# Transposes of the next tile ahead of layer 2 in TensorE's slots

**Trace summary.** The page is one execution under the profiler, slowest core; times in us unless marked ns, Lnnn a source line. Parts: engine busy times, 40 slices in busy tenths (PEclk is TensorE's granted clock), DMA queues, the critical chain, the costliest instruction groups (busy, mean ns, idle before and its releaser), DMA issues.

```text
span 539.3 us, 9275 instructions
## 1 busy us (share of the span) xinstructions
PE 492.8 (91%) x3179; PEld 449.9 (83%) x3179; DVE 436.9 (81%) x766; ACT 389.9 (72%) x1128; POOL 249.5 (46%) x260
## 2 busy tenths in 40 slices
PE   0497989989999999998999999999999999999990
PEld 0257989879999999997888888888888888889990
DVE  3878887999998989999998998988988978449420
ACT  1576888978888969798886876867786785564430
POOL 3257632645473757746556284363571550300211
PEclk9999999999999999999999999999999999999996
DMA  3877531546254554645556255254452450100100
GB/s 102 286 206 220 152 117 54 163 137 205 95 171 157 158 196 140 237 136 158 170 177 206 69 171 186 74 194 150 131 163 96 130 150 0 41 1 1 40 21 19
DMA packets 18836, 71.17 MB, mean 132 GB/s; under 512 B 4569, under 2 KB 5753, under 8 KB 18774
## 3 DMA queue, kind: packets, MB, share of 16 engines
q0 software_dynamic: 15408, 65.75, 38.7%
q1 hardware_dynamic: 3376, 4.79, 2.8%
HBM read 64.12 MB, written 6.85 MB: 132 GB/s over the span
## 4 chain that ended last, share of the span: by engine, by line
PE 74%; DVE 14%; issue 4%; DMA 3%; ACT 2%; POOL 0%; DVEq 0%; SPq 0%; POOLq 0%; ACTq 0%
PE l1ps L679 28%; PE l1ps L683 15%; PE yps L697 14%; PE yps L701 7%; DVE work L899 4%; PE l1ps L686 4%; DVE work L888 3%; PE tps L664 3%; DVE work L910 1%; DMA dstp<-tail 1%; DVE hl L988 1%; DVE inl L992 1%; PE tpr L667 1%; PE l1ps L639 1%; DMA work<-in_L_gnn_W 1%
## 5 line engine op out<-in xcount | busy, mean ns | idle before, releaser
L360 POOL DMA_INDIRECT work<-in_edge_attr,idx x98 | 125.1, 1277 | 166.8 <-DVE work L910 78.2
L497 ACT ACTIVATE hff<-l1ps,b1e 128x512 f32<-128x512 f32 (+2 forms) x128 | 74.8, 584 | 99.5 <-PE l1ps L686 98.1
L679 PE MATMUL l1ps<-inh,w1h 128*128 128x512 f32 (+2 forms) x512 | 116.3, 349 | 4.0 <-ACT hh L499 1.5
L683 PE MATMUL l1ps<-inl,w1h 128*128 128x512 f32 (+2 forms) x512 | 112.6, 341 | 1.8 <-DVE inl L992 1.8
L488 ACT ACTIVATE work<-work,mk 128x96 f32<-128x96 f32 x403 | 113.7, 369 | 0.0
L679 PE MATMUL l1ps<-inh,w1l 128*128 128x512 f32 (+2 forms) x512 | 112.3, 341 | 0.0
L899 DVE TENSOR_TENSOR work<-work 128x192 f32<-128x192 f32 (+9 forms) x154 | 110.4, 738 | 1.1
L379 POOL DMA_INDIRECT out_y<-xr,oidx x49 | 67.6, 1379 | 90.0 <-DVE xr L1019 73.9
L988 DVE TENSOR_TENSOR hl<-hff,hh 128x512 fp32r<-128x512 f32 (+2 forms) x128 | 72.1, 567 | 45.8 <-ACT hh L499 29.3
L697 PE MATMUL yps<-w2h,hh 128*128 128x256 f32 x392 | 99.5, 284 | 0.0
L697 PE MATMUL yps<-w2l,hh 128*128 128x256 f32 x392 | 98.2, 280 | 0.0
(11 more groups left out here) (162 smaller groups left out, 556.1 us busy)
## 6 DMA issues: line engine op xcount, KB each, us to landing
work<-in_L_gnn_W SPq DMA_DIRECT2D x2, 1024.0 KB, 6.2
work<-in_edge_attr,idx POOLq DMA_INDIRECT x98
xr<-in_L_gnn_W SPq DMA_DIRECT2D x1, 1024.0 KB
xr<-in_x,nid POOLq DMA_INDIRECT x49
out_y<-xr,oidx POOLq DMA_INDIRECT x49
work<-in_dst SPq DMA_DIRECT2D x1, 415.0 KB
dstp<-in_dst SPq DMA_DIRECT2D x1, 415.0 KB
hff<-in_L_gnn_W SPq DMA_DIRECT2D x3, 128.0 KB
```

The lines of the kernel that those rows point to most:

```text
L360: pool.indirect_dma_start(out=runs[:, j * k * F:(j + 1) * k * F], out_offset=None, in_=edge, in_offset=bass.IndirectOffsetOnAxis(ap=idx[:, ...
L497: act.activation(hf[C % 2][:, 0:cols], l1ps[C % 2][:, 0:cols], ACT.Relu, bias=b1e[:, m:m + 1])
L679: pe.matmul(ps, wt[:, c, ks(m)], inh[b % 2][:, c, 0:cols], start=(c == 0 and wt is w1h), stop=False)
L683: pe.matmul(ps, w1h[:, c, ks(m)], inl[b % 2][:, c, 0:cols], start=False, stop=False)
```

**Timings so far.**

| | before |
|---|---|
| median of three runs | 542.56 us |
| profiled execution, own time | 541.06 us |
| its span in the profile | 539.3 us |
| PE busy | 492.8 us (91%) |
| DVE busy | 436.9 us (81%) |
| ACT busy | 389.9 us (72%) |
| PE share of the chain that ended last | 74% |
| PE busy from 330 to 470 us | 140.00 of 140 us |
| PE busy from 200 to 330 us | 125.92 of 130 us |

**Reference program.**

```python
h = relu(layernorm(x))                          # 6250 x 256
out1 = segment_sum(edge_attr, dst)              # 6250 x 96
out2 = segment_max(edge_attr, dst)              # 6250 x 96
out3 = out1 / max(cnt, 1)
z = concat([h, out1, out2, out3, u[0]], axis=1) # 6250 x 608
y = relu(z @ W1 + b1) @ W2 + b2                 # 1024 hidden, 256 out
return x + (y + h)
```

**Modification.** In every slot but the first of a batch, the transposes of the slot now follow layer 1 directly, and layer 2 of the chunk `C - 2` comes behind them. No other engine's program is changed.

```diff
@@ TensorE, loop over C
                 if C and m == 0:
                     layer2(C - 2)
                 layer1(C)
-                if C >= 2 and m:
-                    layer2(C - 2)
                 for k in range(width(s + 1) if s + 1 < NB else 0):
                     if trans_at(s + 1, k) == m:
                         transposes(s + 1, k)
+                if C >= 2 and m:
+                    layer2(C - 2)
```

**Outcome.** Run time went up by 1.0%.

The changed kernel takes 547.94 us (median of four runs, 547.59 to 549.5) against 542.54 us before (also a median of four runs), 5.4 us more. The ratio is 1.0102, with a 95% interval of 1.0081 to 1.0123. The profiled execution took 547.76 us and has a span of 546.0 us, 6.7 us longer than the profiled span before. One execution of the kernel before, among those that stand beside the runs of the late and the early batches, took 1740.34 us, and the differences there are given with it and without it.

The account below looks back on a forecast made before the run. TensorE was taken to bound the stretch from 330 to 470 us, with no work added or removed. Losses of 4.0, 1.1 and 1.7 us less 2.4 us gained made +4.4 us, so 547.0 us, range 543.4 to 549.5.

Parts of the forecast that it names:

- Four waits of 1.0 us in slot 4: Batches of four tiles: transposes behind layer 1 stand about 1.0 us until the shared PSUM bank is free; four times, 4.0 us.
- ScalarE's queue holds the read-out: Slot 4: ScalarE reads tile 0 out only after squares and norms, so nothing frees the bank earlier; otherwise about 540.5 us.
- The wait of 2.57 us for the bank at 249 us: Where TensorE already waits 2.57 us for the bank, layer 2 no longer fills part of the gap: 1.1 us more.
- the sum: Whole kernel: 4.0 + 1.1 + 1.7 - 2.4 = +4.4 us, so 547.0 us; slower with 0.82.
- Gains of at most 2.5 us at batch starts: Some batch starts: layer 1 waits for the tile transposed last, which would come 0.7 to 1.1 us earlier; 2.4 us taken off.
- waits for `cat`: Earlier batches: smaller losses from cat tiles that ScalarE finishes late, about 1.5 to 2 us together, entered as 1.7.
- all the rest: Outside slot 4: 1.7 us lost to late cat tiles in earlier batches, less 2.4 us gained at batch starts.

**Why the kernel became slower, and where the prediction hit and missed.**

The forecast was 547.0 us, 4.4 us more than before; 547.94 us were measured, 5.4 us more. The main cause is the wait for the one PSUM bank of the transposes in slot 4 of the batches of four tiles. Tile 0 goes into the bank in slot 3. ScalarE reads it out only behind the squares and norms in its queue, VectorE after that, and layer 1 of slot 4 is over before the bank is free. Before, layer 2 ran in that gap. Now the transposes stand at the head of TensorE's queue and wait, and layer 2 waits with them. The change made in the last eight batches alone, which hold four such slots, cost 4.9 to 5.1 us; in the first eight alone, 0.4 to 0.6 us. With only this one tile put back behind layer 2, the changed kernel took 540.75 us, against 542.77 us for the kernel before on that chip; with only this tile moved, it took 549.24 us.

- **Four waits of 1.0 us in slot 4, 4.0 us: right, slightly too small.** The changed kernel has them at 285, 324, 363 and 402 us with 0.94 to 1.05 us of idle time. Each cost 1.11 to 1.22 us between the ends of layer 1, because 0.17 us that layer 2 would use lie under the modelled end of the last matmul. Together they are 4.6 us.
- **ScalarE's queue holds the read-out, so earlier transposes do not free the bank earlier: right.** The read-out started 0.11 us before the last matmul of layer 1 after the change and 0.10 us before. With the read-out moved ahead of the squares and norms in the changed kernel, three of the four waits vanished and the kernel took 545.3 us, 2.6 us less; the same move in the kernel before gave 0.7 us. One wait stayed at 1.02 us, since VectorE's reduction tree was the later one there. The Trainium skill, "Trainium Architecture — The Big Picture", section "Inside one NeuronCore", says that each engine has its own instruction stream and that they meet only through semaphores; the traces agree, as the read-out of ScalarE ended 3.4 us before VectorE took the tile up in that slot.
- **The wait of 2.57 us for the bank at 249 us would grow by 1.1 us: not in the changed kernel.** There it stayed at 2.56 us. The slot before it waited 1.06 us for a late `cat` tile, so that the last matmul of layer 1 started 0.72 us later, and the bank came free 0.35 us earlier. With the slot 4 tile alone moved, the wait grew to 3.63 us as forecast.
- **The clock was left out of the sum.** Behind that wait, the granted clock is half of full speed from about 250.0 to 253.4 us, 1.2 GHz and not 2.4. The last matmuls of layer 1 in slots 4 and 5 start at 245.92 and 254.10, 8.18 us apart, against 245.20 and 251.83, 6.63 us before. Both spans hold one wait of the same length and the same work, so 1.55 us are the clock's. A second such stretch, behind a wait of 1.82 us at 115 us, put layer 1 back by 1.25 us and was made up by 202 us, where both kernels are level again. The two rows of the changed kernel, then that of slot 5 before:

```profile
245.92 0.34 PE L686 MATMUL l1ps<-inr,w1r 96*128 96x384 f32 x1
...
254.10 0.34 PE L686 MATMUL l1ps<-inr,w1r 96*128 96x384 f32 x1
...
251.83 0.34 PE L686 MATMUL l1ps<-inr,w1r 96*128 96x384 f32 x1
```

Windows of the changed kernel, with columns window, length, busy time of PE, PEld, DVE, ACT and POOL, then the granted clock, DMA share and GB/s:

```profile
248.00:250.00 2.00, 1.18 (x11) 1.21 (x12) 2.00 (x4) 1.51 (x6) 1.70 (x2) 0.99 0.31 108
250.00:254.00 4.00, 4.00 (x18) 4.00 (x17) 3.83 (x8) 0.20 (x1) 1.54 (x2) 0.58 0.67 173
```

The same windows of the kernel before:

```profile
248.00:250.00 2.00, 0.83 (x7) 0.86 (x8) 2.00 (x4) 1.55 (x6) 1.70 (x2) 1.00 0.27 98
250.00:254.00 4.00, 4.00 (x28) 4.00 (x27) 3.86 (x7) 2.33 (x7) 1.91 (x2) 1.00 0.69 172
```

- **Gains of at most 2.5 us at batch starts: the cause was partly misnamed.** The waits for `inh` fell: 1.02 to 0.29 us at 230 us (the profile names no releaser in either row; before, `inh` was written 0.05 us ahead of the matmul), and 0.42 us at 200 us to none. Between the ends of layer 1 that is 0.7 and 0.6 us, and 0.4 us more at the batch start at 265 us: 1.8 us together, where the sum had taken 2.4 us. The wait for `inl` at 116 us did not fall (1.61 before, 1.82 after): the tile was read out as `inh` at 111.17 and not at 112.11, but VectorE took up `inl` only at 114.58, behind 2.3 us of its tree. Not foreseen at all was that layer 2, now later, waits less for `hl`: 2.8 us before, 1.1 us after. Against it stand 2.6 us more of waits for `cat`, where 1.5 to 2 us had been estimated.
- **What the parts give together: two errors that partly cancel.** The sum had 5.1 us for slot 4, the four waits and the one at 249 us, and took 0.7 us off for all the rest. For slot 4 the runs show 6.5 us (the tile moved alone, 549.24 against 542.77 us) to 7.2 us (the changed kernel, 547.94 us, against the one with the tile put back, 540.75 us). The rest made the kernel 2.0 us faster (ratio 0.9953, 0.9936 to 0.997). Both were sized too small, with opposite signs, and so the total was off by only 1.0 us. Of slot 4's part the four late batches are 4.6 us. What is left of it, 1.9 to 2.6 us, belongs to the fifth such batch, near 250 us: both in the changed kernel and with this tile alone moved, TensorE waits there for the bank and then runs at the lower clock. Which of the shortened waits gave the 2.0 us of the rest was not isolated; with the change in the late batches alone, the trace shows no gain outside slot 4, which points to the early ones.

**What to carry to other kernels.**

Before you move a producer forward in an engine's queue, look at who empties the buffer that it writes, and at what stands ahead of that work in the other engine's queue. That the input is ready is only half of the condition: if the buffer is still full, the gap that other work had covered becomes idle time. Here one tile of four had that problem, and moving all the others gained 2.0 us; so decide slot by slot. To size such a wait, take the times between like points of the pipeline (the ends of layer 1), as the idle time printed beside a matmul leaves out its modelled tail.

**What the runs showed of the hardware.**

A wait of the same length may or may not be followed by a lower clock. Before the change, TensorE waited 2.57 us up to 249.17 and was granted full clock behind it. After it, the wait was 2.56 us up to 248.82, and about 3.4 us at 1.2 GHz followed, from 1.1 us after its end. The kernel changed only in its late batches had the wait of 2.57 us at 249.32 and no such stretch; the one changed only in its early batches had 2.55 us at 248.00 and the stretch. Up to there the first and the third of these run one program, and so do the second and the fourth. It is not the earlier wait of 1.06 us at 242 us alone that decides: the kernel before with the early read-out had no such wait, waited 2.59 us up to 249.64, and its granted clock was 0.80 from 248 to 250 us and 0.67 from 250 to 254.

Nor does one program always do the same. In its first eight batches the changed kernel has the program of the one changed only in its early batches. Both wait for `inl` at the start of the same batch, the changed kernel in the first row:

```profile
115.33 0.96 PE L683 MATMUL l1ps<-inl,w1h 128*128 128x384 f32 x4 [1.82 <-DVE inl L992]
...
116.13 0.97 PE L683 MATMUL l1ps<-inl,w1h 128*128 128x384 f32 x4 [1.84 <-DVE inl L995]
```

Behind the first, TensorE was granted 1.2 GHz from 116.8 to 120.3 us; behind the second, 2.4 GHz throughout. The Trainium skill, "TensorE: Matmul & The Clock Gate", section "What's actually happening", calls the number of slow matmuls at the start of a kernel run-variable for one and the same kernel; these two traces show the like in the middle of a kernel, with 3.4 us and none. What decides was not settled here.
